# Raw weight loads ahead of the finished job's stores in the DMA queue of the attention steps

### What is the reference?

```python
x = x + attn(layernorm(x))
x = x + ffn(layernorm(x))

# attn(x), norms are RMS norms with weights
h = rmsnorm(x, attn_norm_w)
q, k, v, g = h @ q_w, h @ k_w, h @ v_w, h @ g_w      # 8 heads, 64 wide (v, g: 128)
o = chunk_retention(rope(q) * DK**-0.5, rope(k), v)  # state carried from chunk to chunk
h = rmsnorm(o, gnorm_w) * silu(g)                    # per head
r = h @ o_w + x
gate, y = split(rmsnorm(r, mlp_norm_w) @ gate_w)
return r + (silu(gate) * y) @ down_w

# ffn(x)
h = silu(x @ w_gate) * (x @ w_up)
return keep_2_largest_of_4(h) @ w_down
```

### Which lines change?

In the loop over the steps the call that stores the second piece of the finished job is moved behind the call that loads the next job's raw weights. For a job of the attention's MLP the four loads of 128 KB go ahead of four stores; for a job of the ffn they go ahead of ten (eight of them in rows of 256 bytes). No transfer is added or removed, and no wait is changed: both calls wait for the same count of `job_lo`.

```diff
@@ -513,13 +513,13 @@
                     load_raw_down(job)
                 store_x2(t)
                 load_x(t + 3)
-                if job is not None:
-                    store_job(job, 1)
                 if t + 2 == JOB_STEP:
                     sp.wait_ge(w_lo, NP1)
                     load_raw(0)
                 if job is not None and job + 1 < JOBS:
                     load_raw(job + 1)
+                if job is not None:
+                    store_job(job, 1)
             sp.wait_ge(x2_out, 16 * (STEPS - 3))
             sp.wait_ge(job_out, job_stored(JOBS, -1))
             load_xn(0)
```

### Where does the old version spend its time?

One profiled execution on the slowest core, in us unless ns is written; L12 is line 12 of the kernel. 1 busy time (PEld: TensorE's weight loads), 2 busy tenths in 40 slices (PEclk: granted clock), 3 DMA queues, 4 the chain that ended last, 5 costly groups with the idle time before them and its releaser, 6 DMA issues. The chain is left out here.

```text
span 2665.7 us, 33713 instructions
## 1 busy us (share of the span) xinstructions
PE 2606.5 (98%) x13016; PEld 2155.0 (81%) x13016; DVE 1549.8 (58%) x2277; ACT 773.7 (29%) x1167; POOL 857.9 (32%) x886
## 2 busy tenths in 40 slices
PE   7999999999999999999999999999999999999999
PEld 6877888777777787888888888888888888888887
DVE  6454445454444465554545545576767687776667
ACT  4333333333333322221311312222322232232222
POOL 1243434444444410423324233122222223222223
PEclk9999999999999999999999999999999999999999
DMA  4133343444444436567576575665566457455654
GB/s 164 64 111 130 114 141 111 110 110 116 118 116 111 116 113 250 217 207 281 197 258 244 205 289 205 228 228 209 205 233 229 174 214 272 177 202 210 220 209 134
DMA packets 248395, 482.60 MB, mean 181 GB/s; under 512 B 131152, under 2 KB 150736, under 8 KB 234448
## 3 DMA queue, kind: packets, MB, share of 16 engines
q1 hardware_dynamic: 248272, 480.98, 52.3%
HBM read 392.05 MB, written 88.87 MB: 180 GB/s over the span
## 5 line engine op out<-in xcount | busy, mean ns | idle before, releaser
L401 PE MATMUL ps<-XCh,WU 128*128 128x512 f32 x1512 | 588.8, 389 | 4.4 <-DMA WU<-wu_dram 1.8
L403 PE MATMUL ps<-XCh,WU 128*128 128x512 f32 x1512 | 588.3, 389 | 0.0
L402 PE MATMUL ps<-XCl,WU 128*128 128x512 f32 x1512 | 588.3, 389 | 0.0
L673 POOL TENSOR_TENSOR hh<-C 128x512 f32<-128x512 f32 x108 | 150.7, 1395 | 834.2 <-ACT C L840 834.2
L664 POOL TENSOR_TENSOR UTl<-hh,UTh 128x512 fp32r<-128x512 f32 x216 | 279.1, 1315 | 332.2 <-ACT UTh L811 332.2
L401 PE MATMUL ps<-WD,UTh 128*128 128x512 f32 x864 | 338.5, 392 | 3.8 <-DVE res L1095 2.7
L403 PE MATMUL ps<-WD,UTl 128*128 128x512 f32 x864 | 337.1, 390 | 0.0
L402 PE MATMUL ps<-WD,UTh 128*128 128x512 f32 x864 | 337.0, 390 | 0.0
L401 PEld LDWEIGHTS ps<-XCh,WU 128*128 128x128 f32 x1512 | 283.8, 188 | 65.5 <-DVE p L1169 2.7
L403 PEld LDWEIGHTS ps<-XCh,WU 128*128 128x128 f32 x1512 | 283.8, 188 | 58.9
L402 PEld LDWEIGHTS ps<-XCl,WU 128*128 128x128 f32 x1512 | 283.8, 188 | 58.7
(11 more groups left out here) (121 smaller groups left out, 3696.0 us busy)
## 6 DMA issues: line engine op xcount, KB each, us to landing
WU<-wu_dram SPq DMA_DIRECT2D x108, 1792.0 KB, 7.3
WD<-wd_dram SPq DMA_DIRECT2D x216, 512.0 KB, 4.8
xt<-L_attn_hidden_states SPq DMA_DIRECT2D x32, 256.0 KB, 2.9
x_dram<-rc SPq DMA_DIRECT2D x32, 256.0 KB, 2.0
wu_dram<-stage SPq DMA_DIRECT2D x64, 128.0 KB, 2.2
wu_dram<-bl SPq DMA_DIRECT2D x64, 128.0 KB, 2.1
stage<-x_dram SPq DMA_DIRECT2D x8, 1024.0 KB, 7.3
res<-x_dram SPq DMA_DIRECT2D x8, 1024.0 KB, 7.7
```

The costliest lines, as they stand in the source:

```text
L401: pe.matmul(dst, lh, rh, start=start, stop=False, skip_group_check=True)
L402: pe.matmul(dst, lh, rl, start=False, stop=False, skip_group_check=True)
L403: return pe.matmul(dst, ll, rh, start=False, stop=stop, skip_group_check=True)
L673: pool.tensor_tensor(hh[:, s % 2, u, 1], C21[:], C22[:], ALU.mult).then_inc(hh2_ok, 1)
```

### How long did it take before?

| what | value |
|---|---|
| profiled execution, time | 2667.52 us |
| its span | 2665.7 us |
| PE busy over the span | 2606.5 us, 98% |
| PE busy from 100 to 400 us | 292.93 us |
| PE busy from 400 to 600 us | 191.48 us |
| PE busy from 600 to 860 us | 245.98 us |
| PE busy from 960 to 2666 us | 1693.43 us of 1706 |
| step at 611 us: sums of squares (L1023), start and length | 622.16, 1.22 us |
| same step: head scales (L598, L600), end | 627.63 us |
| same step: ScalarE's rounding of the first piece (L734), start | 625.32 us |
| same step: ScalarE's first copy of the transposed output (L743), start | 629.63 us |

### Faster or slower?

The edit saved 1.8% of the run time.

The changed kernel takes 2619.34 us (median; 2618.33 to 2620.46) against 2670.14 us before: 0.9815 of the time, with a 95% interval of 0.9803 to 0.9827.

The account below looks back on a forecast made before the run. TensorE was taken to set the pace, idling at the attention output's transposes. Later steps 23 to 26 us plus early steps 5 to 7, less 1 to 3, made 28 us saved: 2642 us, range 2636 to 2655.

Parts of the forecast that it names:

- The main cause, and the mechanism: Raw loads issued at 617.83 us behind ten stores; moved to about 612.1, they let combinations, head scales and transposes come earlier.
- the gain of a later step: TensorE's wait at the attention output's transposes, 1.6 us a step over 16 ffn-job steps, closes almost wholly: 23 to 26 us.
- The term of the early steps: Eleven attention-MLP jobs: loads ScalarE waits for come earlier and give back up to 0.7 us of TensorE idling: 5 to 7 us.
- The deduction of 1 to 3 us: Taken off the saving for steps where the chain of squares, sums, head scales and scaling just fails to meet TensorE.
- The named danger: Loads ahead hold up the stores' small packets, ScalarE rounds late, TensorE waits 0.4 us a step longer: 2681 us; slower 0.02.
- GpSimd's program order: In later steps GpSimd makes head scales after combinations that need the raw loads; the change brings them some 1.9 us earlier.

### Why the prediction fell short

**The main cause, and the mechanism, were right.** The raw loads of the next weight job stood behind the stores of the finished one, ten in a later step (5.7 us of issuing), and everything that needs them was late. After the change the first load is issued 14.5 us after the transposes instead of 20.7, the combinations start 5.5 to 6 us earlier, the head scales come in time and TensorE's wait falls from 33.5 to 0.3 us. The runs show it as a deadline: with the loads only half way up, five stores still ahead of them, the kernel took 2620.64 us against 2619.34 with none ahead and 2670 with all. Its later steps were as short as with none ahead, and in the one shown GpSimd's combinations ended 0.3 us before they would have delayed the head scales.

**The term that was mis-sized is the gain of a later step.** The prediction took TensorE's recorded idle time, 26.2 us over 16 steps or 1.6 us a step, as all that the late loads cost, and put 23 to 26 us on the later steps. They gave 38.9 us: a later step went from about 32.0 to 29.45 us, some 2.6 us. What lies between is TensorE's time that the idle rows don't hold:

- After seven of the gaps in the old order (six of them in later steps) TensorE ran its next matmuls at the lower of its two clock levels: the granted clock in the 12 us around those transposes is 0.86, and the starts of the 512-column matmuls stand 0.43 us apart instead of 0.23. With two operations of 1.65 us put ahead of the head scales, which opened a gap of 2.79 us in each step, a drop cost 1.6 us (34.07 against 32.46 us a step); seven make 11 us.
- Each gap cost 0.2 to 0.25 us more than its recorded length: with one such operation and a gap of 0.91 us the step took 30.61 us, not 29.45 + 0.91 = 30.36. For 25 gaps that is some 6 us.

The sum is 33.5 + 11 + 6 = 50.5 us, against the 49.8 us by which the steps became shorter. It also fits single steps before: after the drop at 501 us the step was 32.19 us long, and 29.45 + 0.91 + 0.25 + 1.6 is 32.2. Both hidden items count as busy time in the profile: PE's busy time fell by 16.9 us with not a matmul fewer, which is the 11 and the 6 together.

The Trainium skill, "TensorE: Matmul & The Clock Gate", section "Back-to-back issue gap", gives the spacing of isolated matmuls as N / 1.2 ns at the lower level and N / 2.4 + 2.5 ns at the higher, 427 and 216 ns for 512 columns. The trace's 0.43 us agrees with the first; its 0.23 us lies a little above the second, though the matmuls here are not isolated but come in a stream with weight loads between them.

**This sum is an account of where the time lay, and not three causes.** With eight extra transposes put into TensorE's gaps under the old order, four of the five drops after the gaps so filled went, and the kernel took 2668.24 us, the same as before. The later steps' length was set by the way around through SyncE's stores, the loads, the combinations, the head scales and the scaled output; a TensorE that kept its clock only waited longer for it. The two costs could be won back only together, by taking the late loads off that way.

**The term of the early steps was mis-sized too.** The prediction gave eleven steps 5 to 7 us, from 7.0 us of recorded waits. They gave 11.0 us by the steps, and with the new order for the later jobs alone the kernel took 2629.55 us, 10 us above the full change. One gap among them was 2.7 us long and was followed by the lower clock, and they had about the same hidden 0.25 us each: nine gaps with 7.2 us idle, 1.6 for the drop and 2.2 hidden make 11.0.

**The deduction of 1 to 3 us was not needed.** The chain of squares, sums, head scales and scaling does meet TensorE: the transposes start at once in every step with a job.

**The named danger did not come.** The stores were feared to land late enough to hold back ScalarE's rounding. They are issued behind the loads now, and ScalarE's waits for them in the stretch from 400 to 920 us are 17.1 us against 13.6 before, all in its slack.

**GpSimd's program order was put too high.** The prediction let the late loads act in the later steps only through the head scales that stand behind the combinations. With the head scales moved ahead and the transfers left in the old order the kernel took 2660.99 us, against 2668.37 for the kernel before, run beside it: 7 of the 51 us. The gap at the transposes went in the later steps, but ScalarE now rounded late, its q and k copies waited behind, and TensorE waited 1.1 us a step for those; in the early steps ScalarE's own wait for the loads, ahead of its squares, remained and the steps grew by 1 us. The remedy is in the queue, where the loads become late, and not in one of those who wait for them.

### What carries over to other kernels?

In a queue that one engine issues in order, put the transfers that something waits for ahead of those that nothing waits for soon; find the deadline of the first kind and the slack of the second, since within the deadline the order is free (with five stores ahead the later steps here were as short as with none, 29.45 us; with ten they took about 32.0). To size such a change, compare the length of a step that has the wait with what its busiest engine needs for it, not the recorded idle time alone: gaps of about 2 us and more mostly left TensorE on its lower clock as well, and the idle rows showed only 33 of 50 us. And an idle gap that was filled with other work gave nothing back here, because the way that made it stayed as long as it was.

### What did the runs show of the hardware?

- Gaps of about 2 us were enough to change TensorE's granted clock. In the kernel before, each of the five gaps of 2.0 to 2.7 us was followed by the lower level (1.2 of 2.4 GHz), two of the five gaps of 1.88 to 1.92 us were, and none up to 1.80 us; a gap of 0.91 us never was in 24 steps. It is no strict rule: in the other runs gaps of 2.40, 2.69, 2.80 and 3.33 us left the clock up once each, while 27 of 29 gaps of 2.76 us and more were followed by the lower level in the run with two operations added.
- With eight transposes of the identity in the gap the lower level followed one of thirteen gaps in place of five, although the recorded rest of the gap was still up to 2.0 us long in those where the clock stayed. Since two unfilled gaps of 2.4 us and more kept the clock in the same run as well (2.69 us at 135 us, 2.40 us at 917 us), it is likely but not shown that the filler did it.
- A gap cost about 0.25 us beyond what the trace records as idle (30.61 us for a step of 29.45 us with a gap of 0.91 us).
